# Three of seven pair chunks split into rounded parts by GpSimd, with its product adds as accumulating DMAs

### What is the reference?

```python
BATCH, FIELDS, DIM, CROSS = 512, 39, 16, 128
e = jnp.stack([tbl_0[ids[:, 0]], ..., tbl_38[ids[:, 38]]], axis=1)
x0 = xk = e
outs = []
for W in (f0, f1, f2):
    b, f, d = x0.shape
    g = xk.shape[1]
    z = jnp.einsum('bfd,bgd->bfgd', x0, xk).reshape(b, f * g, d)
    cur = jnp.einsum('bpd,pm->bmd', z, W)
    outs.append(cur)
    xk = cur
z = jnp.sum(jnp.concatenate(outs, axis=1), axis=-1)
h = jnp.concatenate([z, dense_ctx], axis=1)
h = jnp.maximum(h @ W_top1 + b_top1, 0.0)
h = jnp.maximum(h @ W_top2 + b_top2, 0.0)
y = h @ W_top3
```

### What was edited?

For steps after the first, GpSimd copies three of the seven pair chunks (0, 2 and 4) into a rounded part and subtracts it for the rest; TensorE then takes these chunks with three rounded matmuls instead of one of float32. The weights of these chunks are split once, by ScalarE and VectorE. GpSimd's two adds a tile become DMAs that it issues and that add onto its accumulator in SBUF, except in the last tile. VectorE takes over the small copy of row numbers, merges a tile's accumulators after chunk 3 of the next tile instead of at the tile's end, and folds two chunks later. The places of the pair multiplies and sums in a step are moved. Some small buffers come to share memory (left out below).

```diff
--- before.py
+++ after.py
@@ -84,11 +84,16 @@
 
 
 AT_ROWS = 2
-AT_MULTIPLY = [2, 3, 5, 8, 11, 14, 17]
-AT_SUM = [7, 10, 13, 16, 19, 22, 25]
+SPLIT = [0, 2, 4]
+SPLIT_BUFS = 2
+SPLIT_AT = [(0,), (2,), (4,), (), (), ()]
+SPLIT_AT_FIRST = [(), (), (0,), (2,), (4,), ()]
+AT_ROWS_TAKEN = 10
+AT_MULTIPLY = [1, 2, 3, 8, 11, 14, 16]
+AT_SUM = [9, 10, 14, 15, 19, 20, 25]
 AT_R0 = 29
-AT_MULTIPLY_FIRST = [12, 13, 15, 17, 19, 21, 23]
-AT_SUM_FIRST = [15, 17, 19, 21, 23, 25, 26]
+AT_MULTIPLY_FIRST = [11, 12, 13, 16, 17, 19, 21]
+AT_SUM_FIRST = [18, 19, 20, 21, 24, 25, 28]
 
 
 def multiplies_at(s):
@@ -102,7 +107,7 @@
 PAIR_BUFS = 3
 GATHERS_BEGUN = 4
 GATHERS_AT = [(4, 5), (6,), (7,), (0,), (1, 2), (3,)]
-AT_FOLD, AT_X2 = 2, 3
+AT_MERGE, AT_FOLD, AT_X2 = 3, 4, 5
 AT_S = 8
 R1_LATE = 2
 
@@ -123,12 +128,16 @@
             return ctx.enter_context(nc.semaphore(name))
 
 
-        ids_sb = sb("ids_sb", [GF, STEPS * SPT], i32)
         rows_sb = sb("rows_sb", [GF, STEPS * SPT], i32)
+        ids_sb = rows_sb
         offsets_sb = sb("offsets_sb", [GF, 1], i32)
         identity_sb = sb("identity_sb", [GF, GF], f32)
         w0 = sb("w0", [GF, PAIR_CHUNKS * CROSS], f32)
         pairs = sb("pairs", [GF, PAIR_BUFS, GROUPS * P], f32)
+        w0_hi = sb("w0_hi", [GF, len(SPLIT), CROSS], f32r)
+        w0_lo = sb("w0_lo", [GF, len(SPLIT), CROSS], f32r)
+        pairs_hi = sb("pairs_hi", [GF, SPLIT_BUFS, GROUPS * P], f32r)
+        pairs_lo = sb("pairs_lo", [GF, SPLIT_BUFS, GROUPS * P], f32r)
         w1_hi = sb("w1_hi", [P, FIELDS * CROSS], f32r)
         with ExitStack() as until_layer_2:
             w1_lo = until_layer_2.enter_context(
...
@@ -220,9 +229,11 @@
         x0_first_loaded = sem("x0_first_loaded")
         diag_cleared = sem("diag_cleared")
         diag_loaded = [sem("diag_loaded0"), sem("diag_loaded1")]
-        g_op = sem("g_op")
+        g_op, g_last = sem("g_op"), sem("g_last")
         ones_set = sem("ones_set")
         w0_ready = sem("w0_ready")
+        w0_hi_ready, w0_lo_ready = sem("w0_hi_ready"), sem("w0_lo_ready")
+        pairs_hi_ready, pairs_lo_ready = sem("pairs_hi_ready"), sem("pairs_lo_ready")
         w1_hi_ready = sem("w1_hi_ready")
         w1_lo_ready = sem("w1_lo_ready")
         transposed = sem("transposed")
@@ -261,6 +272,14 @@
 
             return GF
 
+        def splits_to(s, c):
+
+            return (s - 1) * len(SPLIT) + SPLIT.index(c) + 1
+
+        def adds_to(n, c):
+
+            return n * (G_OPS * 16) + G_OPS_TO[c] * 16
+
         def wait(engine, semaphore, value):
 
             if not isinstance(value, int) or value > 0:
@@ -390,13 +409,6 @@
 
         @block.gpsimd
         def _(gp):
-            def take_rows(s, par, pair):
-
-                wait(gp, gather_done[par], pair * SPT * 16)
-                gp.sem_inc(waits_over, 1)
-                nc.gpsimd.tensor_copy(rows_now[:, par, :],
-                                      rows_sb[:, bass.ds(s * SPT, SPT)]).then_inc(rows_taken, 1)
-
             def gather(s, par, pair, which):
 
                 gp.wait_ge(rows_taken, s)
@@ -417,13 +429,39 @@
                 n, tp = s * GROUPS + t, (par * GROUPS + t) % 2
                 width = chunk_fields(c) * CROSS
                 gp.wait_ge(prod_ready, n * PRODUCTS + PRODUCTS_TO[c])
-                wait(gp, g_op, n * G_OPS + G_OPS_TO[c] - 1)
-                nc.gpsimd.tensor_tensor(acc_g[:, tp, 0:width], acc_g[:, tp, 0:width],
-                                        prod[:, SLOT[c], 0:width], ALU.add).then_inc(g_op, 1)
+                gp.sem_inc(waits_over, 1)
+                last = isinstance(n, int) and n == TILES - 1
+                wait(gp, g_op, n * (G_OPS * 16) if last else adds_to(n, c) - 16)
+                gp.sem_inc(waits_over, 1)
+                if last:
+                    wait(gp, g_last, G_OPS_TO[c] - 1)
+                    nc.gpsimd.tensor_tensor(acc_g[:, tp, 0:width], acc_g[:, tp, 0:width],
+                                            prod[:, SLOT[c], 0:width], ALU.add).then_inc(g_last, 1)
+                else:
+                    nc.gpsimd.dma_start(acc_g[:, tp, 0:width], prod[:, SLOT[c], 0:width],
+                                        accum_op=ALU.add).then_inc(g_op, 16)
+
+            def split_pairs(s, c):
+                width, k = tiles_of(s) * P, SPLIT.index(c)
+                hi = pairs_hi[:, k % SPLIT_BUFS, 0:width]
+                both = pairs[:, c % PAIR_BUFS, 0:width]
+                gp.wait_ge(pairs_ready, s * PAIR_CHUNKS + c + 1)
+                gp.sem_inc(waits_over, 1)
+
+                if k >= SPLIT_BUFS:
+                    gp.wait_ge(pairs_used, s * PAIR_CHUNKS + SPLIT[k - SPLIT_BUFS] + 1)
+                else:
+                    gp.wait_ge(pairs_used, s * PAIR_CHUNKS)
+                gp.sem_inc(waits_over, 1)
+                nc.gpsimd.tensor_copy(hi, both).then_inc(pairs_hi_ready, 1)
+                gp.wait_ge(pairs_hi_ready, splits_to(s, c))
+                nc.gpsimd.tensor_tensor(pairs_lo[:, k % SPLIT_BUFS, 0:width], both, hi,
+                                        ALU.subtract).then_inc(pairs_lo_ready, 1)
 
             def step(s, par, pair):
 
 
+                split_at = SPLIT_AT_FIRST if isinstance(s, int) and s == 0 else SPLIT_AT
                 for t in range(tiles_of(s)):
                     for i, c in enumerate(c for c in range(Y_CHUNKS) if KIND[c] == ADD_G):
                         if i < 2:
@@ -432,9 +470,10 @@
                                 if has(s, 2):
                                     gather(s + 2, par, pair + 1, GATHERS_AT[at])
                             elif has(s, 3):
-                                if GATHERS_AT[at][0] == 0:
-                                    take_rows(s + 3, 1 - par, pair + 1 + par)
                                 gather(s + 3, 1 - par, pair + 1 + par, GATHERS_AT[at])
+                            if has(s, 1):
+                                for chunk in split_at[at]:
+                                    split_pairs(s + 1, chunk)
                         add(s, par, t, c)
 
             gp.wait_ge(ids_loaded, 32)
@@ -447,9 +486,7 @@
                     out=gathered[:, 0, r * DIM:(r + 1) * DIM], out_offset=None, in_=table,
                     in_offset=bass.IndirectOffsetOnAxis(ap=rows_sb[:, r:r + 1], axis=0),
                 ).then_inc(gather_done[0], 16)
-            take_rows(1, 1, 0)
             gather(1, 1, 0, range(SPT))
-            take_rows(2, 0, 1)
             gather(2, 0, 1, range(GATHERS_BEGUN))
             run_steps(gp, step, 2)
 
@@ -499,7 +536,7 @@
                     if KIND[c] == ADD_V:
                         wait(act, v_op, (n - 1) * V_OPS + V_OPS_TO[c])
                     else:
-                        wait(act, g_op, (n - 1) * G_OPS + G_OPS_TO[c])
+                        wait(act, g_op, adds_to(n - 1, c))
                     into = prod[:, SLOT[c], :]
                 for i in range(chunk_fields(c)):
                     f = c * YF + i
@@ -539,6 +576,10 @@
                                  ACT.Copy).then_inc(rep_ready, 1)
             act.wait_ge(ones_set, 1)
             copy_rows(0, 0, 0)
+            act.wait_ge(w0_ready, 1)
+            nc.scalar.activation(
+                w0_hi[:, :, :], w0[:, :].rearrange("p (c h) -> p c h", h=CROSS)[:, 0:5:2, :],
+                ACT.Copy).then_inc(w0_hi_ready, 1)
             round_x1(0, 0)
             run_steps(act, step)
 
@@ -592,13 +633,25 @@
                     dve.wait_ge(x0_first_loaded, 2 * 16)
                 else:
                     dve.wait_ge(x0_loaded, loads_to(s))
+                first = isinstance(s, int) and s == 0
                 if c >= PAIR_BUFS:
-                    dve.wait_ge(pairs_used, s * PAIR_CHUNKS + c - PAIR_BUFS + 1)
-                else:
-                    wait(dve, pairs_used, (s - 1) * PAIR_CHUNKS + max(
-                        i for i in range(PAIR_CHUNKS) if i % PAIR_BUFS == c) + 1)
+                    if c - PAIR_BUFS in SPLIT and not first:
+                        dve.wait_ge(pairs_lo_ready, splits_to(s, c - PAIR_BUFS))
+                    else:
+                        dve.wait_ge(pairs_used, s * PAIR_CHUNKS + c - PAIR_BUFS + 1)
+                elif not first:
+                    before = max(i for i in range(PAIR_CHUNKS) if i % PAIR_BUFS == c)
+                    if before in SPLIT and not (isinstance(s, int) and s == 1):
+                        dve.wait_ge(pairs_lo_ready, splits_to(s - 1, before))
+                    else:
+                        dve.wait_ge(pairs_used, (s - 1) * PAIR_CHUNKS + before + 1)
                 nc.vector.tensor_tensor(pairs[0:rows, buf, 0:width], x0_rep[0:rows, 0:width],
                                         shifted, ALU.mult).then_inc(pairs_ready, 1)
+
+            def take_rows(s, par, pair):
+                wait(dve, gather_done[par], pair * SPT * 16)
+                nc.vector.tensor_copy(rows_now[:, par, :],
```

(42 more changed lines are left out.)

### What does the profiler show before the change?

How to read it: one execution, slowest core, us unless ns; L and a number is a source line. 1 busy time by engine, 2 the same in 40 slices (tenths; PEclk the granted TensorE clock), 3 DMA queues, 4 the chain that set the end, 5 groups by cost and what they waited for, 6 DMA issues and landing times.

```text
span 653.7 us, 13225 instructions
## 1 busy us (share of the span) xinstructions
PE 640.2 (98%) x2641; PEld 485.2 (74%) x2641; DVE 556.1 (85%) x1400; ACT 542.6 (83%) x1893; POOL 380.1 (58%) x341
## 2 busy tenths in 40 slices
PE   6889999999999999999999999999999999999998
PEld 6567777777777777777777777777777777786673
DVE  1687998989889889898998988989889889898982
ACT  4178898998989989899898898998989989898851
POOL 6765575666655666656767565666655656333530
PEclk9889999999999999999999999999999999999999
DMA  6172033021130221303202123032130220201100
GB/s 228 23 209 91 12 93 100 13 92 42 61 98 12 91 71 34 97 11 91 88 18 96 28 74 99 12 91 52 51 98 11 91 87 18 95 4 63 71 1 0
DMA packets 29801, 42.75 MB, mean 65 GB/s; under 512 B 16772, under 2 KB 25468, under 8 KB 27313
## 3 DMA queue, kind: packets, MB, share of 16 engines
q1 hardware_dynamic: 24019, 41.18, 19.7%
q0 software_dynamic: 5632, 1.35, 2.4%
q10 hardware_dynamic: 130, 0.00, 0.0%
HBM read 39.23 MB, written 1.91 MB: 63 GB/s over the span
## 4 chain that ended last, share of the span: by engine, by line
PE 90%; DVE 3%; ACT 2%; DMA 2%; issue 2%; POOL 1%; SPq 0%; DVEq 0%; ACTq 0%
PE y_ps L775 21%; PE y_ps L776 21%; PE y_ps L777 21%; PE x_ps L761 14%; PE s_ps L785 5%; ACT prod L506 1%; PE y_ps L864 1%; POOL gathered L446 1%; DMA x_shifted<-x_scratch 1%; PE y_ps L866 1%; PE y_ps L865 1%; PE y_ps L882 1%; DVE acc_v L643 1%; PE y_ps L810 1%; PE y_ps L871 1%
## 5 line engine op out<-in xcount | busy, mean ns | idle before, releaser
L506 ACT ACTIVATE prod<-y_ps,x_rows 128x128 f32<-128x128 f32 x1216 | 339.2, 397 | 44.5 <-PE y_ps L777 37.4
L775 PE MATMUL y_ps<-w_hi,x_hi 128*128 128x512 f32 (+1 forms) x640 | 308.8, 483 | 1.8 <-ACT x_hi L479 1.2
L421 POOL TENSOR_TENSOR acc_g<-acc_g,prod 128x512 f32<-128x512 f32 x128 | 172.9, 1351 | 175.5 <-ACT prod L506 174.2
L776 PE MATMUL y_ps<-w_lo,x_hi 128*128 128x512 f32 (+1 forms) x640 | 249.9, 390 | 0.0
L777 PE MATMUL y_ps<-w_hi,x_lo 128*128 128x512 f32 (+1 forms) x640 | 249.3, 390 | 0.0
L636 DVE SCALAR_TENSOR_TENSOR acc_v<-y_ps,x_rows,acc_v 128x128 f32<-128x128 f32 x768 | 215.4, 342 | 5.2 <-PE y_ps L777 2.8
L411 POOL DMA_INDIRECT gathered<-in_table,rows_now x168 | 179.5, 1068 | 54.1 <-issue 31.7
L643 DVE TENSOR_TENSOR acc_v<-acc_v,prod 128x512 f32<-128x512 f32 (+1 forms) x192 | 135.6, 706 | 53.8 <-ACT prod L506 53.2
L775 PEld LDWEIGHTS y_ps<-w_hi,x_hi 128*128 128x128 f32 x640 | 120.6, 188 | 45.8 <-ACT x_hi L479 1.8
L776 PEld LDWEIGHTS y_ps<-w_lo,x_hi 128*128 128x128 f32 x640 | 121.0, 189 | 40.6 <-issue 0.3
L777 PEld LDWEIGHTS y_ps<-w_hi,x_lo 128*128 128x128 f32 x640 | 120.4, 188 | 25.7
(11 more groups left out here) (80 smaller groups left out, 285.6 us busy)
## 6 DMA issues: line engine op xcount, KB each, us to landing
x_shifted<-x_scratch SPq DMA_DIRECT2D x20, 1228.5 KB
x_rep<-x_scratch SPq DMA_DIRECT2D x21, 175.5 KB
x_diag<-x_rows SPq DMA_DIRECT2D x176, 7.5 KB
gathered<-in_table,rows_now POOLq DMA_INDIRECT x168
S<-in_w SPq DMA_DIRECT2D x6, 416.0 KB, 7.7
w_raw<-in_w SPq DMA_DIRECT2D x1, 1344.0 KB, 7.2
x_scratch<-gathered SPq DMA_DIRECT2D x21, 58.5 KB
wt_sb<-in_wt SPq DMA_DIRECT2D x1, 768.0 KB
```

Of the source, the lines that this page charges most:

```text
L421: nc.gpsimd.tensor_tensor(acc_g[:, tp, 0:width], acc_g[:, tp, 0:width], prod[:, SLOT[c], 0:width], ALU.add).then_inc(g_op, 1)
L506: last = nc.scalar.activation(into[:, i * CROSS:(i + 1) * CROSS], y_bank(c)[:, i * CROSS:(i + 1) * CROSS], ACT.Copy, scale=x0_rows[:, par, ...
L775: mm(y, hi, w1_hi[:, w], start=True, stop=False)
L776: mm(y, hi, w1_lo[:, w], start=False, stop=False)
```

### How long did it take before?

| | |
|---|---|
| median of 3 runs | 655.81 us (653.01 to 657.57) |
| profiled execution, its own time | 655.51 us |
| its span in the profile | 653.7 us |
| TensorE (PE) busy | 640.2 us, 98% |
| VectorE (DVE) busy | 556.1 us, 85% |
| ScalarE (ACT) busy | 542.6 us, 83% |
| GpSimd (POOL) busy | 380.1 us, 58% |
| share of the chain that ended last | PE 90%, DVE 3%, ACT 2%, DMA 2%, issue 2%, POOL 1% |
| DMA moved | 42.75 MB, mean 65 GB/s |
| granted clock, mean | 0.995 |

### What was expected?

TensorE was taken to set the pace: 0.12 us a chunk, three chunks a step, 20 full steps save 7.5 us, a floor near 648 us. With most of the gain arriving, 649.5 us, range 646 to 668.

### Faster or slower?

Run time went up by 28.9%.

The changed kernel takes 843.6 us (median of four runs, 840.39 to 846.67), the kernel before 654.6 us: 1.289 times as long, 95% interval 1.283 to 1.294. Forecast were 649.5 us. The profiled execution took 843.34 us, and its span is 841.3 us against 653.7 us, so 187.6 us have to be found.

What follows compares the result with a forecast made beforehand.

Steps and rivals of the forecast that it cites:

- 7.5 us less TensorE work: Pair chunks on TensorE: three rounded matmuls save 0.12 us a chunk, three chunks a step, 20 full steps.
- a small lateness of the adds absorbed: VectorE's merge, moved three chunks later: slightly late adds cost nothing, as VectorE still waits 12.6 us in 160.
- TensorE work that goes away counts in full, unless another engine takes its place.: TensorE, busy 98% of the span and 90% of the last chain: removed work shortens the kernel, 7.5 us.
- GpSimd's new work fits a step of 26.7 us.: GpSimd: six 1.39 us adds go; six DMA issues, three copies and three subtractions come, fitting three 8.9 us tiles.
- Two landings take 7 to 9 us of 8.9.: Chained add DMAs, two a tile: each estimated at 2.5 to 3.5 us beyond its issue, within an 8.9 us tile.
- lateness during the loads: Add DMAs late only during the pair loads: the kernel would take some 665 us.
- VectorE still waits 12.6 us in 160 for products, so a small lateness is absorbed.: VectorE's merge, three chunks later: its 12.6 us of waiting in 160 was taken as room for late adds.
- The strongest way to the other side: about 725 us.: Adds landing after 4 us or more hold merge and product buffers: 64 tiles at 1.2 us more; slower overall 0.30.
- 10 us a tile: Chain of two add DMAs in the strongest way to the other side: it passes this length against 8.9 us.

### Why was the prediction wrong?

Forecast were 649.5 us, from 7.5 us less TensorE work, with a small lateness of the adds absorbed. Measured were 843.6 against 654.6 us.

**The main cause.** TensorE works in program order, and the third layer's sum of a tile stands behind chunk 8 of the next. Its input now comes too late, so TensorE stands: 127.6 us ahead of these sums, 0.3 us before the change. Its busy time grows by 55.7 us besides, for less work, while its mean granted clock goes from 0.995 to 0.927. That is 183.0 of the 187.6 us by which the span grew; how much of the 55.7 us is the clock was not measured by itself.

**What makes the input late.** With splits and late merge, but the adds left out altogether, the kernel took 734.3 us, so 109 us of the loss come with the DMAs. With the DMAs kept and six sevenths of the shifted pair load left out it took 752.3, so 91 of these 109 us come with one landing a step that meets the load. The other 80 us stand with the late merge and the splits together, and no run parts them. These parts hold in this order only. The DMAs alone, without late merge and splits, took 834.4 us, the late merge alone 825.1 and the split alone 720.1, against 657.2 us with the moved places and none of the three. Each alone already sets a longer step, and a second one is mostly hidden behind it.

**"TensorE work that goes away counts in full, unless another engine takes its place."** The size was right: a split chunk occupies TensorE 0.53 us instead of 0.65. The condition was not followed up. The split alone costs 63 us, as GpSimd's copies and subtractions, 4.7 us a step (three of 0.53 and 1.03 us), stretch VectorE's operations on two SBUF operands. Against the kernel with the moved places alone, its adds went from 725 to 952 ns and its folds from 466 to 729 ns, and TensorE stood 43.4 us ahead of the third-layer sums instead of 1.5. VectorE had little room before: in 160 us its groups add up to 159 us, with overlaps, and it was idle for some 15. The 7.5 us never showed.

**"GpSimd's new work fits a step of 26.7 us."** It fits, but room on the engine was the wrong question. What counts is also which VectorE operation runs beside it. With the late merge and GpSimd additions, and no splits, the fold falls beside the add of chunk 4 and takes 1492 ns on average, and the kernel 825 us. With splits and the late merge, leaving GpSimd's additions out brought the fold from 917 to 420 ns and the kernel from 820.6 to 734.3 us.

**"Two landings take 7 to 9 us of 8.9."** In a quiet stretch that holds: a DMA of 256 KB lands 3.4 us after its issue, and the next one goes out 4.0 us after it. Beside the pair load, a DMA issued 0.13 us after it took 8.9 us. The prediction gave lateness during the loads some 665 us; with most of the load left out the changed kernel lost 91 us less. In 180 us the merge waited for a landing five times, once in each step, 17.4 us in all.

**"VectorE still waits 12.6 us in 160 for products, so a small lateness is absorbed."** This is the step that failed worst. Idle time of VectorE says nothing of how late the third-layer input may come. That was to be read at the sum: in one tile the input ended at 307.91 us and TensorE reached the sum at 309.41, so 1.5 us were free, and 0.75 to 2.2 us in eight tiles. The move puts a merge (0.68 us), a fold (0.41) and four products (1.1) between chunk 3's add and the input, 2.2 us in all. This difference stood in the trace before. With the adds left out, TensorE waited for the input in all of 18 tiles, though in a tile with one of the longest of these waits a VectorE add was held up by the splits as well. Put alone into the kernel, the late merge cost 168 us, part of it through the fold that it moves beside GpSimd's add.

**"The strongest way to the other side: about 725 us."** The mechanism named, two landings in a row that hold the merge, is real: with splits, the merge at the tile's end and DMAs, VectorE waited 49.6 us in 180 for them, and the kernel took 833 us. The size was too small. The estimate has 10 us a tile; with the DMAs alone a tile took 12.0 us and the kernel 834.4, as the landing beside the load was left out of that figure.

### What carries over to other kernels?

When an operation is moved later on an engine, look for its consumer on the engine that sets the pace, and measure in several tiles how early the result was there; the idle time of the engine that makes it is no measure of that. When a link in such a chain becomes a DMA, price its landing beside the largest load of the same step, if both are released at the same point. A second engine's spare time is not free, if its operations run at the same time as those of a full engine that they can hold up.

### What did the runs show of the hardware?

VectorE's operations on two SBUF operands that began inside a GpSimd addition or subtraction nearly always lasted until it was over. Of 44 such cases between 300 and 400 us in three runs, 42 ended after it; in the other two GpSimd's addition itself took 2.0 and 2.1 us in place of 1.3. A fold of 414 ns took 1.49 us beside an add of 1.29 us. Products that read one operand from PSUM stayed at 340 to 343 ns in every run. The Trainium skill, "SBUF — State Buffer", section "SBUF: two separate sides", says that VectorE operations with two SBUF inputs and GpSimd operations that read SBUF take one port pair by an exclusive lock, for the whole instruction. The trace agrees: that fold ended at 410.10 us, 0.28 us after the add.

A DMA of 256 KB that adds from SBUF onto SBUF kept GpSimd for 0.94 us and landed 3.4 us after its issue; beside a 1.2 MB load from another queue it took 8.4 to 8.9 us. The Trainium skill, "DMA: Bandwidth & Descriptors", section "Queues, rings and completion order", says that each DMA engine takes turns between the queues that have work. With six sevenths of that load left out the kernel was 91 us faster, which fits it; the turns themselves no run shows.

A long stand costs TensorE something afterwards as well. These are the windows of the changed kernel around the stand that ended at 425.69 us (window, length, busy us and instructions of PE, PEld, DVE, ACT and POOL, granted clock, DMA share, GB/s):

```profile
420.00:425.60 5.60, 2.20 (x10) 1.44 (x8) 2.44 (x9) 3.00 (x11) 1.45 (x2) 1.00 0.41 128
...
427.20:430.60 3.40, 3.40 (x11) 2.51 (x9) 2.22 (x6) 3.10 (x11) 2.11 (x3) 0.51 0.41 72
430.70:433.00 2.30, 2.30 (x12) 1.84 (x11) 1.71 (x6) 1.67 (x7) 2.21 (x3) 1.00 0.07 8
```

TensorE stood for 3.5 us at the higher level, resumed, and then fell to the lower one (0.51 of 2.4 GHz), although it was busy all the time from 427.2 to 430.6. A 512-column matmul followed the one before after 0.43 us in place of 0.23, and from 430.7 us the clock was back at the higher level. Each of the five stands of 3.5 to 4.1 us between 300 and 480 us was followed by 3 to 4 us at the lower level.
